# Embedding tiles of 128 and 117 rows in place of one tile for each pair of images, in a fused vision-transformer kernel on one core

**Trace summary.** One profiled execution on the slowest core, in us unless ns is written; L12 is line 12 of the kernel. 1 busy time (PEld: TensorE's weight loads), 2 busy tenths in 40 slices (PEclk: granted clock), 3 DMA queues, 4 the chain that ended last, 5 costly groups with the idle time before them and its releaser, 6 DMA issues. The chain is left out here.

```text
span 450.0 us, 12242 instructions
## 1 busy us (share of the span) xinstructions
PE 400.3 (89%) x4646; PEld 350.6 (78%) x4646; DVE 300.8 (67%) x676; ACT 217.9 (48%) x567; POOL 266.5 (59%) x247
## 2 busy tenths in 40 slices
PE   3896689999999999999999978887499889998796
PEld 3896678898889889888888867666398778997684
DVE  2775467686687688578677768586386576765154
ACT  3433444545546536626735635644103347664463
POOL 8675348869879888978978855534214264541000
PEclk9998699999999999999999999999799999999999
DMA  8431011111211211111110000000200212200044
GB/s 237 181 87 49 2 28 45 39 30 28 56 30 28 56 28 31 33 51 28 30 28 1 4 1 2 4 1 2 76 20 0 77 53 68 76 12 1 0 144 143
DMA packets 10951, 20.41 MB, mean 45 GB/s; under 512 B 1152, under 2 KB 5632, under 8 KB 10896
## 3 DMA queue, kind: packets, MB, share of 16 engines
q1 hardware_dynamic: 10896, 19.64, 14.7%
HBM read 16.43 MB, written 3.21 MB: 44 GB/s over the span
## 5 line engine op out<-in xcount | busy, mean ns | idle before, releaser
L523 ACT COPY probsT<-p_pT 128x392 f32<-128x392 f32 x64 | 28.0, 489 | 70.3 <-PE p_pT L279 70.3
L701 POOL TENSOR_TENSOR patch_lo<-patches,patch_hi 128x588 fp32r<-128x588 f32 x22 | 32.3, 1467 | 27.2 <-ACT patch_hi L459 27.2
L646 DVE TENSOR_REDUCE row_max<-p_s 128x16 f32<-128x784 f32 x32 | 31.2, 974 | 25.2 <-PE p_s L261 25.2
L738 POOL TENSOR_SCALAR xn<-h_all,moments,rstd 98x256 f32<-98x256 f32 x32 | 39.8, 1243 | 3.3
L771 POOL TENSOR_SCALAR xn_all<-h_all,moments,rstd 98x256 f32<-98x256 f32 x32 | 39.4, 1231 | 3.3
L338 PE MATMUL p_s<-w_tok_hi,patch_hi 128*98 128x256 f32 x192 | 31.4, 301 | 7.1 <-ACT w_tok_hi L489 7.1
L475 ACT COPY v_blocks<-p_s 49x128 f32<-49x128 f32 x128 | 33.4, 261 | 8.4 <-PE p_s L316 5.6
L530 ACT ACTIVATE probs<-scores 128x392 f32<-128x392 f32 x64 | 30.9, 532 | 10.6 <-DVE scores L651 10.6
L768 POOL TENSOR_TENSOR rstd<-var_eps,minus_half 98x1 f32<-98x1 f32 x32 | 18.2, 570 | 28.4 <-DVE var_eps L677 28.4
L279 PE MATMUL p_pT<-consts,probs 128*128 128x128 f32 x256 | 35.0, 280 | 0.0
L279 PEld LDWEIGHTS p_pT<-consts,probs 128*128 128x128 f32 x256 | 27.4, 141 | 9.3 <-issue 9.2
(11 more groups left out here) (164 smaller groups left out, 1091.8 us busy)
## 6 DMA issues: line engine op xcount, KB each, us to landing
patches<-in_patchesT SPq DMA_DIRECT2D x27, 294.0 KB, 2.7
out_rows<-final SPq DMA_DIRECT2D x8, 392.0 KB
w_e<-in_L_ffn_Wqkv SPq DMA_DIRECT2D x8, 384.0 KB, 3.2
k_blocks<-in_patchesT SPq DMA_DIRECT2D x5, 294.0 KB, 7.7
wo_e<-in_L_ffn_Wo SPq DMA_DIRECT2D x8, 128.0 KB, 2.5
k_blocks<-in_L_tok_W SPq DMA_DIRECT2D x2, 384.0 KB, 4.8
k_blocks<-in_L_attn_w_qkv SPq DMA_DIRECT2D x1, 768.0 KB, 9.2
consts<-in_consts SPq DMA_DIRECT2D x1, 344.0 KB, 8.8
```

Source lines behind the costliest of these rows:

```text
L646: nc.vector.tensor_reduce(row_max[:], view(p_s, 0, P, 0, [[512, STRIPS], [T, SH], [1, T]]), AX, ALU.max).then_inc(dve_max, 1)
L701: nc.gpsimd.tensor_tensor(patch_parts[u % 2][1][:], raw_patches(u), patch_parts[u % 2][0][:].bitcast(F32), ALU.subtract).then_inc(pool_plo, 1)
L738: nc.gpsimd.tensor_scalar(xn[u % 2][0:TOK, :], h_all[0:TOK, u * D:(u + 1) * D], moments[0:TOK, 0:1], rstd[0:TOK, 0:1], ALU.subtract, ALU.m ...
```

**Old kernel.**

| | before |
|---|---|
| median of the runs | 452.83 us |
| the profiled execution: its time / its span | 451.82 / 450.0 us |
| PE busy / VectorE / ScalarE / GpSimd, of the span | 89% / 67% / 48% / 59% |
| 0 to 40 us: PE, VectorE, GpSimd busy; granted clock | 29.65, 22.14, 29.36 us; 1.00 |
| 40 to 60 us: PE, VectorE, GpSimd busy; granted clock | 13.81, 11.54, 6.17 us; 0.66 |
| 140 to 180 us: PE, VectorE, GpSimd busy; granted clock | 39.30, 30.27, 34.27 us; 1.00 |
| 260 to 290 us: PE, VectorE, GpSimd busy; granted clock | 25.11, 21.00, 16.83 us; 1.00 |

**Computes.**

```python
h = patches @ W + b                          # 3136 x 768 @ 768 x 256
h = h + attention(layernorm(h))              # per image: 49 tokens, 16 heads of 16, rotary, causal softmax
h = h + experts(layernorm(h))                # 8 experts, each takes the top 6 of 49 tokens of every image

def attention(x):                            # b_proj is not zero
    Q, K, V = split(x @ w_qkv); Q = rope(Q); K = rope(K)
    A = softmax(where(causal, Q @ K.T / 4, -1e9))
    return (A @ V) @ w_proj + b_proj
```

**Modification.** The 3,136 rows are embedded in 26 tiles instead of 32: every 245 rows (five images) make a tile of 128 and one of 117. The embedded tile goes to one of three buffers `h_tile`; it is normalised and transposed as 128 rows there, its transposed columns go to the places of the images in one to three pieces (one ScalarE and one VectorE instruction each), and its rows are sent by DMA inside SBUF to their pair's place in `h_all`, on the same queue as the patches. The fill takes seven tiles, puts the queries and keys earlier and uses four banks for the values. Tiles 7 and 9 go through the bank of the projection (`p_mix`) early in steps 0 and 1. Matmuls on zeros are put at the start, and on the identity in the last steps and ahead of the routing. Some buffers share memory, and the masks have their own input.

```diff
+BLOCK = 5 * T
+TILES = 2 * ((ROWS + BLOCK - 1) // BLOCK)
+FILL_TILES = 7
+EMBEDDED = {0: (7, 8), 1: (9, 10), 4: (11,), 5: (12,), 6: (13,), 8: (14,), 9: (15,), 10: (16,), 11: (17,), 12: (18,),
+            13: (19,), 14: (20,), 16: (21,), 17: (22,), 18: (23,), 20: (24,), 21: (25,)}
+TURNED = {1: (7, 8), 3: (9,), 4: (10,), 5: (11,), 7: (12,), 8: (13,), 9: (14,), 10: (15,), 11: (16,), 12: (17,),
+          13: (18,), 15: (19,), 16: (20,), 17: (21,), 19: (22,), 20: (23,), 21: (24,), 23: (25,)}
...
+        BORROWED = (FILL_TILES, FILL_TILES + 2)
...
+            def rows_by_pair(e):
+                wait_rows(sp, e - 3)
+                wait(sp, dve_h, e + 1)
+                for pair, row, at, n in pair_pieces(e):
+                    sp.dma_start(h_all[row:row + n, pair * D:(pair + 1) * D], h_tile[e % 3][at:at + n, :]
+                                 ).then_inc(s_h[e % 3], 16)
...
-            for u in range(READY, PAIRS):
-                load_patches(u)
+            for e in range(TILES):
+                rows_by_pair(e)
+                if READY <= e + 4 < TILES:
+                    load_patches(e + 4)
...
             def values(p, k):
-                wait(pe, dve_sin, 2 * (g + 1))
-                wait(pe, act_v, 4 * (p - 1))
+                if k >= 2:
+                    wait(pe, dve_h, FILL_TILES)
+                else:
+                    wait(pe, dve_sin, 2 * (g + 1))
+                    wait(pe, act_v, 4 * (p - 1))
...
-            for u in range(3, 7):
+            for u in range(3, 6):
                 first_rows(u - 3)
                 embed(u)
+            first_rows(3)
+            queries_keys(0, 0)
+            embed(6)
             first_rows(4)
-            queries_keys(0, 0)
-            embed(7)
+            queries_keys(0, 1)
             first_rows(5)
-            queries_keys(0, 1)
-            embed(8)
-            first_rows(6)
-            values(0, 0)
-            values(1, 1)
-            first_rows(7)
-            values(2, 0)
-            values(3, 1)
+            for p in range(GP):
+                values(p, p)
             for t in range(LAST):
...
+                for u in new:
+                    if u in BORROWED:
+                        embed(u)
+                if t == 0:
+                    first_rows(6)
                 if exists(t, PAIRS):
                     wait(pe, dve_sub, 2 * (t + 1))
...
-                if exists(t + AHEAD - 1, PAIRS):
+                for u in TURNED.get(t, ()):
                     wait(pe, act_pT, 2 * t)
-                    first_rows(t + AHEAD - 1)
-                if exists(t + AHEAD, PAIRS):
-                    embed(t + AHEAD)
+                    first_rows(u)
+                for u in new:
+                    if u not in BORROWED:
+                        embed(u)
...
+                if t > PAIRS:
+                    keep_clock_up(nc, consts, p_s, 4)
...
             def normal_low(u):
+                for g, to, at, k, n in image_pieces(u):
+                    place = [[XT, DC], [TP, k], [1, n]]
+                    wait(dve, act_xT, image_count(u + 1))
+                    wait(dve, pe_v, GP * (g - 1))
+                    nc.vector.tensor_tensor(view(xnT_parts[g % 2][1], 0, P, to, place),
+                                            view(p_t1, 0, P, at, [[P, DC], [T, k], [1, n]]),
+                                            view(xnT_parts[g % 2][0], 0, P, to, place, F32),
+                                            ALU.subtract).then_inc(dve_xlo, 1)
...
             ident = consts[:, C_ID:C_ID + P]
+            keep_clock_up(nc, consts, banks[0][0], 12)
             pe.wait_ge(r_gate, 1)
```

More of the change, by code:

```diff
@@ L89, in exists, with embedded_by, turned_by, tile_rows @@
     return not isinstance(u, int) or 0 <= u < n
+def embedded_by(t):
+    return FILL_TILES if t < 0 else min(TILES, FILL_TILES + sum(len(e) for s, e in EMBEDDED.items() if s <= t))
+def turned_by(t):
+    return min(TILES, FILL_TILES + sum(len(e) for s, e in TURNED.items() if s <= t))
 def upto(n):
     return max(0, min(n, PAIRS))
+def tile_rows(tile):
+    lo = tile // 2 * BLOCK + tile % 2 * P
+    return lo, min(lo + P, (tile // 2 + 1) * BLOCK, ROWS)
+def pair_pieces(tile):
+    lo, end = tile_rows(tile)
+    at, out = lo, []
+    while at < end:
+        n = min(end, (at // TOK + 1) * TOK) - at
+        out.append((at // TOK, at % TOK, at - lo, n))
+        at += n
+    return out
+def image_pieces(tile):
+    lo, end = tile_rows(tile)
+    at, out = lo, []
+    while at < end:
+        img, n = at // T, min(end, (at // T + 1) * T) - at
+        if out and n == T and out[-1][4] == T and img % GI:
+            out[-1][3] += 1
+        else:
+            out.append([img // GI, img % GI * TP + at % T, at - lo, 1, n])
+        at += n
+    return out
+def image_count(tiles):
+    return sum(len(image_pieces(e)) for e in range(tiles))
+def last_tile(row):
+    return next(e for e in range(TILES) if tile_rows(e)[0] <= row < tile_rows(e)[1])
 def build_attention(nc, io, h_all, xn2_all, logits, consts):
@@ L141, in build_attention @@
         probsT = sb("probsT", HPAIRS * TOK)
-        inverse = sb("inverse", DC * TOK)
+        masks = probsT[:, 0:P + SC + TOK]
+        b_proj = scores[:, 0:D]
+        b_high = scores[:, D:2 * D].bitcast(F32R)
+        row_wide = sb("row_wide", D)
+        inverse = row_wide[:, 0:DC * TOK]
         attnT = sb("attnT", DC * TOK)
@@ L147, in build_attention @@
         row_inv = sb("row_inv", HEADS)
[L148 to L157, removed]
+        small = sb("small", 25)
+        stats, stats2 = small[:, 0:6], small[:, 6:12]
+        moments = [small[:, 12 + 2 * j:14 + 2 * j] for j in range(2)]
+        moments2 = small[:, 16:18]
+        var_eps = [small[:, 18 + j:19 + j] for j in range(2)]
+        var_eps2 = small[:, 20:21]
+        rstd = [small[:, 21 + j:22 + j] for j in range(2)]
+        rstd2 = small[:, 23:24]
+        minus_half = small[:, 24:25]
         p_s = ctx.enter_context(nc.psum_tensor("p_s", [P, STRIPS * 512], F32))
@@ L194, in build_attention, with wait_rows @@
         LAST = PAIRS + 5
-        AHEAD = 9
-        FILL = AHEAD + 1
+        CAST = FILL_TILES + 2
+        BORROWED = (FILL_TILES, FILL_TILES + 2)
         def wait_low(eng, u):
-            wait(eng, *((dve_plo, u + 1) if u < FILL else (pool_plo, u + 1 - FILL)))
+            if u >= CAST:
+                wait(eng, pool_plo, CAST // 2 + u + 1 - CAST)
+            elif u % 2:
+                wait(eng, pool_plo, (u + 1) // 2)
+            else:
+                wait(eng, dve_plo, u // 2 + 1)
+        def wait_rows(eng, e):
+            if e >= 0:
+                eng.wait_ge(s_h[e % 3], 16 * sum(len(pair_pieces(k)) for k in range(e % 3, e + 1, 3)))
         def embed_bank(u):
-            return (2 + u % 2 if u < AHEAD else 2) * 512
+            if u in BORROWED:
+                return p_mix[:, 0:D]
+            col = (2 + u % 2 if u < FILL_TILES else 2) * 512
+            return p_s[:, col:col + D]
         block = ctx.enter_context(nc.Block())
@@ L249, in score @@
                 wait(pe, dve_sub, 2 * t)
-                wait(pe, dve_h, upto(t + AHEAD))
+                wait(pe, dve_h, embedded_by(t - 1))
                 wait(pe, dve_sin, min(2 * GROUPS, 2 * (g + 1) + min(i, 2)))
@@ L271, in transpose_probs @@
                 wait(pe, act_inv, t)
-                wait(pe, act_xT, upto(t + AHEAD))
-                wait(pe, dve_xlo, upto(t + AHEAD))
+                wait(pe, act_xT, image_count(turned_by(t)))
+                wait(pe, dve_xlo, image_count(turned_by(t)))
                 wait(pe, act_pT, 2 * t)
@@ L285, in project @@
                 wait(pe, dve_res, t)
+                wait(pe, dve_h, BORROWED[-1] + 1)
                 for c in range(DC):
@@ L295, in queries_keys @@
                     pe.wait_ge(dve_wqkv, 1)
-                    wait(pe, dve_xlo, GP * (g + 1))
+                    wait(pe, dve_xlo, image_count(last_tile((g + 1) * GT - 1) + 1))
                     wait(pe, act_v, 4 * GP * g)
@@ L387, in second_rows @@
                 last.then_inc(pe_x2T, 1)
[L389 to L392, removed]
+            pe.wait_ge(s_clear, 1)
+            for _ in range(6):
+                nc.tensor.matmul(p_t0[:], v_blocks[:, 0:P], v_blocks[:, 0:512], start=True, stop=True)
             embed(0)
@@ L498, in _ @@
             act.wait_ge(s_rest, 16 * 3)
-            nc.scalar.copy(b_high[:], b_proj[:]).then_inc(s_bhigh, 1)
             nc.scalar.copy(b_rows[0:TP, :], b_proj[0:TP, :]).then_inc(s_brows, 1)
+            nc.scalar.copy(b_high, b_proj).then_inc(s_bhigh, 1)
             normal_high(4)
             patches_high(8)
-            normal_high(5)
             wait(act, pool_turn, 1)
-            wait(act, dve_plo, EARLY)
+            wait(act, dve_plo, EARLY // 2)
+            wait(act, pool_plo, EARLY // 2)
             for j in range(2):
                 block_of_head(0, j)
[L508 to L515, removed]
+            normal_high(5)
```

(107 more changed lines are left out.)

117 lines of the change are left out of this document (60 added, 57 removed).

**Predicted.** The prediction took PE to bound the loop while it embeds. Its terms, 8.5 + 5.5 + 2 - 3 - 1.5 = 11.5 us gained, gave 441.3 us, range 436 to 446.5 us.

**Effect.** New time over old: 0.9888, so faster.

The changed kernel took 446.33 us (median of four runs, 445.19 to 448.73) against 452.81 us for the kernel before on the same chip. The ratio is 0.9888, with a 95% interval of 0.9856 to 0.9921: by 452.81 us that is 5.1 us less, between 3.6 and 6.5, so that the 6.5 us between the two medians lie at the upper edge of it. Seventeen runs of the kernel before, taken with the first experiments, have a median of 451.75 us.

What follows compares the result with a forecast made beforehand.

Steps and rivals of the forecast that it cites:

- Fewer embeddings in the loop: Loop steps 2, 3, 7, 15, 19 and 22 lose their embedding, 1.42 us each: 8.5 us gained.
- 1.5 us for the pieces: Extra pieces of transposed rows cost VectorE and ScalarE some 0.3 us each; part shows where the score waits: 1.5 us lost.
- The wider tile costs PE nothing: Embedding matmuls: 256 moving columns stay, so a tile of 128 rows costs PE what 98 rows cost.
- The fill, forecast 5.5 us: Before the loop: earlier keys and queries and values in four banks bring the first score about 5.5 us sooner.
- two tiles fewer: In the fill: two tiles fewer are embedded, with keys and queries two tiles earlier; part of the 5.5 us.
- Step 0, forecast 2 us gained: First loop step, 11.35 us before: tile 7 fills its wait for the scores, giving 2 us back.
- at full clock: Step 0: condition under which tile 7, filling the wait for the scores, gives 2 us back.
- Step 1, forecast 3 us lost: Second loop step: two embeddings and two transposes in a row, the second behind VectorE's rotary work, lose 3 us.
- The matmuls at the end count zero: End of the kernel: the added matmuls neither gain nor lose time, 0 us in the sum.
- The strongest way to slower: Embedding steps: pieces and wider casts make VectorE or GpSimd the bound, 19 steps 1.3 us longer, about 455 us; slower 0.03.
- the DMA inside SBUF: Sending embedded rows to their pair's place: counted as zero in the sum.

Runs made afterwards that it cites:

- the first experiments: Follow-up runs that include the kernel before with one VectorE instruction of the fill moved behind the query's rotary products: 449.3 us against 451.75 us, ratio 0.9949.
- a variant: The changed kernel with ten 128 x 128 identity matmuls on PE between the fill's values and the first score: 445.35 us, ratio 0.9859 to the kernel before.

**Why the prediction was right in its direction and wrong in its size.**

The forecast was 441.3 us, 11.5 us faster. The change made it 6.5 us faster by the medians (446.33 against 452.81 us) and 5.1 us by the ratio (0.9888, interval 0.9856 to 0.9921), about half of the forecast. The main cause of the gain is twofold: six steps of the loop in which PE no longer embeds (8.96 us in the traces), and a fill whose first score comes 5.18 us sooner. The main cause of the shortfall is steps 0 and 1, into which four tiles were pressed: they lost 5.43 us where the forecast had them lose 1. Their terms in the sum, 2 us gained and 3 us lost, are the steps of the prediction that failed.

- **Fewer embeddings in the loop, forecast 8.5 us less 1.5 us for the pieces: right.** Steps 2, 3, 7, 15, 19 and 22 gained 8.96 us; the 15 other steps up to 21 lost 0.58 us together, so 8.4 us against 7.0. The gain was put a little too small and the loss too large. The shortened steps stop at 6.85 us, where the score waits for the copies of the values. Putting 18 matmuls of an embedding's size back on PE in those six steps alone lengthened them by 7.3 us, so it is mostly PE's work that was won. The wider tile costs PE nothing: in the two fills, at full clock, the 18 matmuls of an embedding took 2.15 us with 128 columns of weights and 2.14 us with 98. The 18 put back took 2.24 us, which is 124 ns a matmul, and those of the embeddings 119 ns. The Trainium skill, "TensorE: Matmul & The Clock Gate", section "Back-to-back issue gap", has the spacing of isolated matmuls at full clock go by the moving columns, which for 256 of them gives about 109 ns, an estimate by its formula; the traces are 10 to 15 ns above it.
- **The fill, forecast 5.5 us: near in size in the profiled pair (5.18 us), wrong in one of its reasons.** Part of the argument was two tiles fewer. With two embeddings' worth of matmuls added to PE in the changed fill the first score moved by 0.50 us only. In the kernel before VectorE stood for 4.44 us at the low part of pair 9's patches, ahead of the rotary products of the queries; with that one instruction moved behind them, and nine pairs still in the fill, the first score came at 45.89 us instead of 49.77, and the kernel took 449.3 us against 451.75 us. Of these 3.88 us, 0.6 were there ahead of the moved instruction, so the order is worth some 3.3 us. The changed fill had its first score anywhere from 44.59 to 46.56 us in four profiled executions, 3.2 to 5.2 us sooner than before, so the order accounts for most of the fill's gain, and the 5.18 us are the luckiest of the four. The rest was not taken apart; from the first value to the first score it took 5.74 us with four banks, 7.08 before, and 7.60 with the instruction moved and two banks. That PE's wait came from VectorE's queue stood in the profile before.
- **Step 0, forecast 2 us gained: wrong, 0.70 us lost.** The forecast let tile 7 fill the wait for the scores "at full clock", and two things in that failed, the clock and a wait behind the tile. The clock: PE idled 2.65 us for sixteen value copies before the first score, the score took 1.58 us and tile 7 took 3.09 us instead of 2.16. With ten identity matmuls in that idle time the score took 0.91 us and the step 10.69 us instead of 12.05, so the clock is 1.36 of the 2.7 us missed. The wait: behind tile 7 the transposed rows of tile 6, which the forecast did not count, held the queries for another 1.33 us, and for 1.49 us with the ten matmuls. No run removes that wait.
- **Step 1, forecast 3 us lost: right in kind, mis-sized; it lost 4.73 us.** The wait of the second transpose, behind VectorE's rotary work, was there as forecast, 2.19 us. What the forecast left out is the clock after it: tile 10 ran its first two passes at about half the pace, 3.46 us for the embedding instead of 2.16. In one execution of a variant the full clock held behind the same wait of 2.19 us, and the step took 12.43 us: 3.38 us lost against the kernel before, near the forecast's 3. With tile 10 put between the two transposes the wait went too and the step took 11.13 us.
- **"The matmuls at the end count zero": wrong, 1.3 us lost.** The gates' exponential waited for the end of PE's last identity matmuls, which ran 2.03 us beyond the logits: it followed the logits after 2.13 us and not after 0.45. From the last logits to the first `chosen` of the routing the changed kernel took 11.40 us and the kernel before, with no identity matmuls ahead of the gates' transpose, 10.09. With those of the last steps left out and the twelve ahead of the gates' transpose kept, the twelve ran at half clock and it took 12.43 us, in one execution.
- **The strongest way to slower, VectorE or GpSimd becoming the bound of the embedding steps, did not happen.** Only steps 10 and 11 show it, by 0.35 and 0.39 us, where the two pieces of the transposed rows delay the embedding's removal from the bank. Its price was also wrong by its own terms: 19 steps at 1.3 us are 24.7 us, which on 441.3 give 466 us and not 455, and after the fill only 17 steps embed. No wait for the DMA inside SBUF is among the waits of the compute engines from 120 to 220 us.

The sum by what was measured: 5.18 - 0.70 - 4.73 + 8.96 - 0.58 - 1.31, and -0.2 for the rest, gives 6.6 us, the difference of the two profiled spans. The profiled execution of the changed kernel was the fastest of its four (445.19 to 448.73 us); what made the others longer no trace shows. The slowest of them has the lowest mean granted clock, 0.977 against 0.986 to 0.988.

**What to carry to other kernels.**

Where work is taken off the bound engine, the steps that lose it gain only down to their next wait (here 6.85 us); and where the schedule then presses what is left into a few steps, count those steps on their own, with the round trip through the other engines between two transposes into one bank. A wait of two or three microseconds on PE can be paid twice, once as the wait and once in the clock after it: 2.19 us of wait were followed by 1.3 us of slow matmuls in the changed kernel, and by none in one variant's execution. And before crediting a fill's gain to less work, look in the other engines' queues for an instruction that stands ahead of the urgent one.

**What the runs showed of the hardware.**

Stretches at half clock, 1.2 GHz, wander from execution to execution in the same code. In the profile of the changed kernel the granted clock was 0.72 on the mean from 20 to 26 us and 1.00 from 26 to 32; in that of the variant without the last steps' identity matmuls, which has the same fill, it was 1.00 from 20 to 26 us and 0.79 from 26 to 34:

```profile
21.97 1.63 PE L426 MATMUL p_s<-w_tok_hi,patch_hi 128*128 128x256 f32 x6
```

```profile
30.26 1.01 PE L386 MATMUL p_s<-xnT_hi,w_qkv_hi 128*128 128x400 f32 x2 [1.10 <-DVE xnT_lo L677]
```

In the second the keys, on the way to the first score, run slow, and that score comes at 46.56 us and not 44.59. The Trainium skill, "TensorE: Matmul & The Clock Gate", section "What's actually happening", says that the number of matmuls that run at the low clock at a kernel's start differs between runs of the same kernel; these traces show such a difference from 20 us on. The wandering may be part of why the changed kernel's four runs lie 3.5 us apart, which wasn't tested, and a fix of one or two microseconds, such as the reordered step 1 (2.65 us in its step, nothing in the median), can be lost again in a later stretch that happens to run at half clock, as the last step's identity matmuls did there (3.47 us and not 2.03).
